# The Scharr convolution of a small vision tower as one product per strip of 32 rows, with the shifted copies read back from device memory

**Trace summary.** The page is one execution under the profiler, slowest core; times in us unless marked ns, Lnnn a source line. Parts: engine busy times, 40 slices in busy tenths (PEclk is TensorE's granted clock), DMA queues, the critical chain, the costliest instruction groups (busy, mean ns, idle before and its releaser), DMA issues. The chain is left out here.

```text
span 545.4 us, 9650 instructions
## 1 busy us (share of the span) xinstructions
PE 438.4 (80%) x3640; PEld 294.7 (54%) x3644; DVE 398.4 (73%) x738; ACT 243.0 (45%) x326; POOL 79.2 (15%) x124
## 2 busy tenths in 40 slices
PE   0768499789999999999999999996995855559654
PEld 0244255557577567757757765774754643324243
DVE  5855815857996998799699789868776265279995
ACT  1033062174457338445733743662473313139562
POOL 6001001010111102020110211101010010003326
PEclk9978679899999999999999999997998885859869
DMA  7705006034215404412440430223040040000004
GB/s 244 244 12 165 2 4 171 1 106 123 68 29 148 118 1 119 136 40 54 122 117 0 117 100 17 77 55 106 1 119 3 1 115 3 1 0 1 0 19 136
DMA packets 42453, 39.48 MB, mean 72 GB/s; under 512 B 5384, under 2 KB 41656, under 8 KB 42424
## 3 DMA queue, kind: packets, MB, share of 16 engines
q1 hardware_dynamic: 42424, 39.09, 25.6%
HBM read 11.36 MB, written 2.10 MB: 25 GB/s over the span
## 5 line engine op out<-in xcount | busy, mean ns | idle before, releaser
L641 DVE TENSOR_REDUCE negm<-score 128x4 f32<-128x1024 f32 x64 | 75.7, 1219 | 18.7 <-PE score L1032 18.1
L853 ACT ACTIVATE pt<-score 128x1024 f32<-128x1024 f32 x64 | 62.0, 1026 | 13.8 <-PE score L1062 13.2
L971 PE MATMUL heads_out<-gpad,band 128*128 128x512 f32 x96 | 52.0, 661 | 18.3 <-DMA halo<-gpad 16.8
L997 PE MATMUL bank<-xt,wqkv 128*128 128x256 f32 x256 | 63.0, 396 | 1.6 <-ACT xt L824 1.6
L997 PEld LDWEIGHTS bank<-xt,wqkv 128*128 128x128 f32 x256 | 48.3, 196 | 14.9 <-issue 7.7
L1032 PE MATMUL score<-ks,qs 96*128 96x256 bf16 x256 | 40.5, 297 | 10.0 <-ACT qp L862 4.1
L468 POOL TENSOR_TENSOR hb<-h,bproj 128x512 f32<-128x512 f32 x16 | 20.3, 1272 | 191.2 <-DVE h L685 132.2
L858 ACT ACTIVATE kp<-kp,small 128x1024 f32<-128x1024 f32 x16 | 18.4, 1149 | 53.3 <-DVE kp L656 53.3
L1062 PE MATMUL score<-qs,ks 99*128 99x256 bf16 x256 | 36.7, 282 | 6.7 <-DMA qs<-mt 5.4
L836 ACT ACTIVATE qkf<-bank,bqk 128x256 f32<-128x256 f32 x64 | 26.7, 468 | 30.6 <-PE bank L997 30.6
L1032 PEld LDWEIGHTS score<-ks,qs 96*128 96x128 bf16 x256 | 24.0, 104 | 26.0 <-DVE negm L641 7.4
(11 more groups left out here) (167 smaller groups left out, 805.3 us busy)
## 6 DMA issues: line engine op xcount, KB each, us to landing
qs<-parts SPq DMA_DIRECT2D x96, 128.0 KB, 2.4
ks<-parts SPq DMA_DIRECT2D x96, 128.0 KB, 2.4
xin<-in_x SPq DMA_DIRECT2D x8, 768.0 KB, 4.9
out_h<-hall SPq DMA_DIRECT2D x8, 256.0 KB, 2.1
wqkv<-in_L_attn_w_qkv SPq DMA_DIRECT2D x1, 768.0 KB, 5.3
wqkv<-in_L_attn_W_qkv SPq DMA_DIRECT2D x1, 768.0 KB, 6.3
kp<-in_L_ffn_w_down SPq DMA_DIRECT2D x1, 704.0 KB, 8.1
pt<-in_L_ffn_w_gate SPq DMA_DIRECT2D x1, 640.0 KB, 6.9
```

The lines of the kernel that those rows point to most:

```text
L641: v.tensor_reduce(negm[0][:, t, n:n + 4], score[g % 2][:, :, :].rearrange("p a (b s) -> p (a b) s", b=2), AX.X, ALU.max, negate=True).then ...
L853: a.activation(pt[:, g % 4].rearrange("p h t s -> p h (t s)"), score[g % 2][:, :, :], ACT.Exp).then_inc(exp_done, 1)
L971: last = mm(edges[:, o, :], band[:, o, dx, :], gpad[:, :, dx:dx + D], start=(dx == 0), stop=(dx == 2))
L997: last = mm(dst[:, c * S:(c + 1) * S], wqkv[L][:, kc, col:col + P], xt[:, kc, :], start=(kc == 0), stop=(kc == KC - 1))
```

**Timings so far.**

| | before |
|---|---|
| median of 3 executions | 544.56 us (544.5 to 551.36) |
| profiled execution: its own time, span of the trace | 547.22 us, 545.4 us |
| PE (TensorE matmul) busy | 438.4 us, 80% of the span |
| PEld (TensorE weight load, overlaps PE) busy | 294.7 us, 54% |
| DVE (VectorE) busy | 398.4 us, 73% |
| ACT (ScalarE) busy | 243.0 us, 45% |
| POOL (GpSimd) busy | 79.2 us, 15% |
| mean busy share of the 16 DMA engines, hardware queue | 25.6%, 39.09 MB |
| mean granted TensorE clock | 0.916 of full speed |

**Task.**

```python
x: (8, 3, 256, 256) float32, scharr: (2, 1, 3, 3) float32

def _L0_tok_ref(x, scharr):
    w = jnp.asarray((0.2989, 0.587, 0.114), dtype=x.dtype)
    gray = jnp.einsum('bchw,c->bhw', x, w)[:, None]
    edges = jax.lax.conv_general_dilated(gray, scharr, window_strides=(1, 1), padding='SAME', ...)
    abs_edges = jnp.sqrt(jnp.square(edges))
    return abs_edges.sum(axis=1) / 2

h = _L0_tok_ref(x, L0_tok_scharr)
h = h + _L0_attn_ref(_layernorm(h, axis=-1), ...)      # softmax attention, 16 heads of 16
h = h + _L0_ffn_ref(_layernorm(h, axis=-1), ...)       # one product with a ternary weight
h = h + _L1_attn_ref(_layernorm(h, axis=-1), ...)      # linear attention, 64 features per head
h = h + _L1_ffn_ref(_layernorm(h, axis=-1), ...)       # gated, quantised to 8 bits over the whole batch
```

**Change tried.**

`band`, `gpad` as an operand of TensorE, and `halo` are replaced. The padded grey image is written by a DMA to a buffer in device memory (`padded`), and five DMAs read it back as `columns`: 102 partitions, being for each strip of 32 image rows the 32 rows at each of the three horizontal shifts, and three shifted copies each of the row above and the row below the strip; the eight strips lie side by side. The convolution of a strip and filter is then one product, with a 102 x 32 weight matrix (`wconv`) and 256 columns, that writes 32 partitions of PSUM: 16 products per image. `edge` shares the memory of `columns`. The factor 0.5 moves from the weights to ScalarE's activation. The read back of an image is issued after the stacking DMAs of the image before it; for image 0 it is issued at once. The loads of the attention weights now follow the read back of image 0, and those of the 8-bit weights come after the load of image 1; `round_weights` on VectorE, and `turn_weights` and its copies on TensorE and ScalarE, come later in the first steps.

```diff
...
 
 
-N_STACK, N_HALO = 16 * 12, 16 * 2
+N_STACK, N_COLS = 16 * 12, 16 * 5
+STRIP = 32
+STRIPS = S // STRIP
+CONV_ROWS = 3 * STRIP + 6
 ROWS_OF_PART = ((0, 3, 5), (1, 4), (2,))
...
 
 
-        taps = sb("taps", [P, 18])
-        band = sb("band", [P, 2, 3, P])
-        halo_w = sb("halo_w", [6, 2, P])
+        taps = sb("taps", [3 * STRIP, 6])
+        wconv = sb("wconv", [CONV_ROWS, 2, STRIP])
+        diagonals = sb("diagonals", [3 * STRIP, 3, STRIP + 2])
+        diagonal = sb("diagonal", [3 * STRIP, STRIP + 2])
         wqkv = [sb(f"wqkv{i}", [P, KC, 3 * D]) for i in range(2)]
...
         xin = sb("xin", [P, CH * T, D])
         gpad = sb("gpad", [P, T, D + 2])
-        halo = sb("halo", [6, T, D])
-        edge = sb("edge", [P, 2, T, D])
-        shift = edge[:].rearrange("p o t d -> p (o t d)")[:, 0:2 * P + 2]
+        columns = sb("columns", [P, STRIPS, D])
+        padded = nc.dram_tensor("padded_gray", (S + 2, D + 2), F32, kind="Internal").ap()
+        edge = columns[:, 0:2 * T].rearrange("p (o t) d -> p o t d", o=2)
+        zeros = columns[0:2].rearrange("p n d -> p (n d)")[:, 0:D + 2]
         h = [sb(f"h{i}", [P, T, D]) for i in range(3)]
...
 
         block = ctx.enter_context(nc.Block())
-        N_CONST, N_TAPS, N_QKV, N_SQUARE, N_MISC, N_PMS = 16, 16 * 5, 16 * 3, (16 * 3, 16 * 2), 16 * 3, 16 * 6
-        BANDS = 20
+        N_CONST, N_TAPS, N_QKV, N_SQUARE, N_MISC, N_PMS = 16, 16 * 7, 16 * 3, (16 * 3, 16 * 2), 16 * 3, 16 * 6
+        BANDS = 6
 
...
                 sp.dma_start(xin[:], x[b].rearrange("c (t p) w -> p (c t) w", p=P)).then_inc(x_in, 16)
 
-            def send_halo(b):
+            def write_padded(b):
 
                 sp.wait_ge(gray_done, b * 2 + 2)
-                for t, row in ((0, gpad[0:1, 1, 0:D]), (1, gpad[P - 1:P, 0, 0:D])):
-                    shifted = bass.AP(row.tensor, row.offset, [list(row.ap[0]), [1, 3], [1, D]])
-                    sp.dma_start(halo[3 * t:3 * t + 3, t, :], shifted).then_inc(halo_in, 16)
+                sp.dma_start(padded[1:S + 1].rearrange("(t p) c -> p t c", p=P), gpad[:]).then_inc(padded_out, 16)
+
+            def read_columns(b):
+
+                sp.wait_ge(padded_out, b * 16 + 16)
+                if first(b):
+                    sp.wait_ge(rows_in, 16)
+                for dx in range(3):
+                    strips = padded[1:S + 1, dx:dx + D].rearrange("(n r) c -> r n c", r=STRIP)
+                    sp.dma_start(columns[STRIP * dx:STRIP * dx + STRIP], strips).then_inc(columns_in, 16)
+                for k in range(2):
+                    edge_row = padded[k * (STRIP + 1):k * (STRIP + 1) + 1, 0:D]
+                    shifted = bass.AP(edge_row.tensor, edge_row.offset,
+                                      [[1, 3], [STRIP * (D + 2), STRIPS], [1, D]])
+                    row = 3 * STRIP + 3 * k
+                    sp.dma_start(columns[row:row + 3], shifted).then_inc(columns_in, 16)
 
...
 
             load_x(0)
-            load(taps[:], scharr.rearrange("(a o) i y x -> a (o i y x)", a=1).to_broadcast([P, 18]), taps_in)
-            sp.wait_ge(halo_zeros, 1)
+            sp.wait_ge(row_zeros, 1)
+            load(padded[0:S + 2:S + 1], zeros, rows_in)
+            for dx in range(3):
+                tap = scharr[:, 0, :, dx]
+                column = bass.AP(tap.tensor, tap.offset, [[0, STRIP], [9, 2], [3, 3]])
+                load_column(taps[STRIP * dx:STRIP * dx + STRIP].rearrange("p (o y) -> p o y", o=2), column, taps_in)
+            sp.wait_ge(taps_zeros, 1)
             for o in range(2):
-                load_column(halo_w[0:3, o, P - 1:P], scharr[o, 0, 2].rearrange("(x a) -> x a", a=1), taps_in)
-                load_column(halo_w[3:6, o, 0:1], scharr[o, 0, 0].rearrange("(x a) -> x a", a=1), taps_in)
-            load_qkv(0, w0, b0)
-            for k, w in enumerate((wg, wu)):
-                load(wn[k][:, 0:MC - 1, :], w[0:(MC - 1) * P].rearrange("(m p) d -> p m d", p=P), w8_in[k])
-                load(wn[k][0:HLAST, MC - 1, :], w[(MC - 1) * P:HID], w8_in[k])
-            load(wdn, wd.rearrange("(c p) n -> p c n", p=P), w8_in[2])
+                for k, (dy, m) in enumerate(((0, 0), (2, STRIP - 1))):
+                    row = 3 * STRIP + 3 * k
+                    load_column(wconv[row:row + 3, o, m:m + 1], scharr[o, 0, dy].rearrange("(x a) -> x a", a=1), taps_in)
 
             def rest_of_weights():
+                for k, w in enumerate((wg, wu)):
+                    load(wn[k][:, 0:MC - 1, :], w[0:(MC - 1) * P].rearrange("(m p) d -> p m d", p=P), w8_in[k])
+                    load(wn[k][0:HLAST, MC - 1, :], w[(MC - 1) * P:HID], w8_in[k])
+                load(wdn, wd.rearrange("(c p) n -> p c n", p=P), w8_in[2])
                 load(wtern[:], wt.rearrange("(c p) n -> p c n", p=P), square_in[0])
...
                         stack_part(i, 1, pi)
                 if here[3]:
-                    send_halo(i + 3)
+                    write_padded(i + 3)
                     if first(i + 3):
-                        rest_of_weights()
+                        read_columns(i + 3)
+                        load_qkv(0, w0, b0)
                 if here[4]:
                     if not first(i + 4):
                         load_x(i + 4)
+                    if here[3] and first(i + 3):
+                        rest_of_weights()
                 if here[2]:
                     for pi in range(PARTS):
                         stack_part(i + 2, 0, pi)
-                    if first(i + 2):
-                        stack_projection()
+                if here[3]:
+                    if not first(i + 3):
+                        read_columns(i + 3)
+                if here[2] and first(i + 2):
+                    stack_projection()
                 if here[0]:
...
             g = nc.gpsimd
 
-            g.memset(halo_w[:], 0.0).then_inc(halo_zeros, 1)
-            g.memset(shift, 0.0).then_inc(shift_set, 1)
+            g.memset(zeros, 0.0).then_inc(row_zeros, 1)
+            g.memset(wconv[:], 0.0).then_inc(taps_zeros, 1)
+            g.memset(diagonals[:], 0.0).then_inc(diagonal_set, 1)
             g.memset(gpad[:], 0.0).then_inc(pad_zeros, 1)
-            g.memset(halo[:], 0.0).then_inc(pad_zeros, 1)
-            pool.wait_ge(shift_set, 1)
-
-            g.affine_select(out=shift, in_=shift, compare_op=ALU.not_equal, fill=1.0, base=P,
-                            pattern=[[-1, 2 * P + 2]], channel_multiplier=1).then_inc(shift_set, 1)
+            pool.wait_ge(diagonal_set, 1)
+
+            g.affine_select(out=diagonals[:], in_=diagonals[:], compare_op=ALU.not_equal, fill=1.0, base=1,
+                            pattern=[[-STRIP, 3], [-1, STRIP + 2]], channel_multiplier=1).then_inc(diagonal_set, 1)
+            pool.wait_ge(diagonal_set, 2)
+            for dx in range(3):
+                rows = slice(STRIP * dx, STRIP * dx + STRIP)
+                g.tensor_copy(diagonal[rows], diagonals[rows, dx, :]).then_inc(diagonal_set, 1)
+                pool.wait_ge(diagonal_set, dx + 3)
             for dst, value in ((ident[:], 0.0), (small[:, 0:2], LN_EPS),
...
             def make_bands():
 
-                dve.wait_ge(shift_set, 2)
+                dve.wait_ge(diagonal_set, 5)
+                dve.wait_ge(taps_zeros, 1)
                 dve.wait_ge(taps_in, N_TAPS)
-
-                v.tensor_scalar(taps[:], taps[:], 0.5, None, ALU.mult).then_inc(bands, 1)
-                v.tensor_scalar(halo_w[:], halo_w[:], 0.5, None, ALU.mult).then_inc(bands, 1)
-                dve.wait_ge(bands, 2)
                 for dy in range(3):
                     for o in range(2):
-                        for dx in range(3):
-                            tap = taps[:, 9 * o + 3 * dy + dx:9 * o + 3 * dy + dx + 1]
-                            mask = shift[:, P - 1 + dy:2 * P - 1 + dy]
-                            if dy == 0:
-                                v.tensor_scalar(band[:, o, dx, :], mask, tap, None, ALU.mult).then_inc(bands, 1)
-                            else:
-                                v.scalar_tensor_tensor(band[:, o, dx, :], mask, tap, band[:, o, dx, :],
-                                                       ALU.mult, ALU.add).then_inc(bands, 1)
-                    dve.wait_ge(bands, 2 + 6 * (dy + 1))
+                        tap = taps[:, 3 * o + dy:3 * o + dy + 1]
+                        band, mask = wconv[0:3 * STRIP, o, :], diagonal[:, dy:dy + STRIP]
+                        if dy == 0:
+                            v.tensor_scalar(band, mask, tap, None, ALU.mult).then_inc(bands, 1)
+                        else:
+                            v.scalar_tensor_tensor(band, mask, tap, band, ALU.mult, ALU.add).then_inc(bands, 1)
+                    dve.wait_ge(bands, 2 * (dy + 1))
 
...
 
                 if first(b):
-                    dve.wait_ge(pad_zeros, 2)
+                    dve.wait_ge(pad_zeros, 1)
+                if later(b):
+                    dve.wait_ge(padded_out, b * 16)
```

(52 more changed lines are left out.)

**Effect.** Run time went up by 11.3%.

The changed kernel takes 610.93 us (606.23 to 615.3, 4 runs) against 547.87 us (544.5 to 551.36, 4 runs) of the kernel before beside it: a ratio of 1.113 (95% interval 1.107 to 1.119), slower by 11%. The forecast was 520 us. The profiled execution has a span of 606.6 us, against 545.4 before.

What follows compares the result with a forecast made beforehand. The prediction took TensorE to set the pace, with VectorE close behind after the change. From 544.6 us it took 24 us for seven images and 2 us at the start, giving 519, stated as 520 us, between 509 and 534.

Steps and rivals of the forecast that it cites:

- The read back of later images has over 20 us of slack.: Column read back of images after the first: claimed to have over 20 us to spare before the convolution.
- TensorE is freed of 4.6 us per image, a step falls by 3.4 us, and seven images give 24 us.: Even stretch: shorter convolution cuts TensorE's work from 45.8 to about 41.2 us; step expected at 43.5 us, 24 us saved overall.
- The cost: New convolution: 32 instructions at 0.067 us each, as in the attention product on L1046, claimed to cost 2.1 us per image.
- The clock, which the forecast took as full throughout.: Even stretch: TensorE counted as busy 48.80 of 50 us at full clock; no clock loss entered the sum.
- The start nets 2 us.: Start of the kernel: tokens some 6 us earlier, but 8-bit weight rounding moves later on VectorE; 2 us net gain.
- The slow case that was named, 552 us,: Strongest way to a slower end: read back delays stacked queries and keys 3 us a step; 552 us, slower given 0.04.
- The other half of the case: Same slow case, at the start: late rounding of the 8-bit weights holds up the first row scores by 8 us.

**Why the prediction was wrong.**

The forecast was 520 us, and the kernel took 611. The main cause: the read back of an image's columns is issued too late, in the one DMA-issuing program behind the twelve copies that stack the bf16 parts of the queries and keys (the stacking copies), and TensorE waits 10.4 us for it in every step. Issued right behind the write instead, with nothing else changed, the kernel took 565 us, 1.027 of the kernel before instead of 1.113. The same displacement in the kernel before, with halo copies of 3 KB in place of a read back of 0.8 MB, made it slower by 12.4%. So the place, not the round trip through device memory, makes most of the loss; 2.7 of the 11.3% are left when it is mended.

**"The read back of later images has over 20 us of slack."** This is the step that failed, and it sets the sign. The forecast took the distance from the grey image (made one step ahead) to the convolution as slack. But a copy starts when its program comes to it. In one step of the changed kernel the write was issued at 194.2 us. The stacking copies ahead of the read back wait for ScalarE to write the first parts until 201.7 and take 7.8 us to issue, so the read was issued at 209.6, and the data were there at 216.4. TensorE was ready at 206.0: at issue, the slack was already -3.6 us. A step is 9.1 us longer (56.0 against 46.9). The wait takes 10.4 us; the convolution with what runs inside it takes 4.1 us, at half clock, against 6.8 us before; together that is 7.7 us more. The other 1.4 us is mostly TensorE's slow clock behind it: from the row scores to the next feed-forward product it takes 4.32 us in this step and 5.06 in the one before, against 3.50 in the kernel before.

**TensorE is freed of 4.6 us per image, a step falls by 3.4 us, and seven images give 24 us.** This step failed too. The cost was right: the 32 instructions take 2.1 us at full clock, as the attention product of the same form did. The gain was nil. Without any read back after image 0 the changed kernel took 1.005 of the kernel before, with a step of 48.0 us. The forecast compared the engines' busy time over a whole step (TensorE 45.8 us, VectorE 40.0 us). In the stretch that the change shortens this says nothing. The trace of the kernel before has this row for the stretch from the convolution's start to the first row scores (behind the length: TensorE, its weight loads, VectorE):

```profile
182.52:189.34 6.82, 6.82 (x24) 2.37 (x23) 6.53 (x13) 2.32 (x3) 2.16 (x3) 1.00 0.57 153
```

VectorE is busy for 6.53 of 6.82 us there. Three chains end together in the kernel before: one step later TensorE is through at 236.19 us; the last stacking copy is issued by 233.04 and lands, by an estimate from the median of 2.4 us, at about 235.4; VectorE frees the second score buffer at 235.37. By these rows, taking 4.6 us from TensorE alone brings about the 0.8 us between. Without the read back it brought 1.4 us: the keys were there 1.9 us after their last copy was issued, and the row scores started 5.39 us after the convolution instead of 6.81. Both followers were shown: in that kernel TensorE waited 2.0 us for the stacked keys; with half of the stacking copies left out as well it waited 2.0 us for VectorE, and the ratio was 1.003. In the kernel before the same omission changed nothing (1.003). The 1.4 us were lost again right behind: from the row scores to the next feed-forward product it took 5.17 us instead of 3.50, most of it by the clock.

**The clock, which the forecast took as full throughout.** In these runs TensorE lost more than the time it waited. Behind the 10.4 us of idle time TensorE's granted clock is 0.50 for 5.7 us; behind 6.2 us of idle time, with the halo copies issued late in the kernel before, 0.51 for 6.2 us; and where it was busy for only 2.35 of 5.39 us, in the kernel without read back, 0.72 over the next 6 us. These are the two levels of 1.2 and 2.4 GHz, and their mixture. Doing each product of the short convolution twice, with no read back, took the ratio from 1.005 to 0.998 and the step from 48.0 to 46.7 us. In one step of each, the row scores came equally soon, and the products behind them took 3.91 us at full clock instead of 5.17: 1.26 us had been lost to the clock. The Trainium skill's page "TensorE: Matmul & The Clock Gate", in its section on oscillation in real kernels, describes a kernel whose compute stretches are shorter than its waits for data and which therefore restarts cold at each one. These traces agree on the slow restart, with 0.50 behind the wait; but here the stretches of work between two waits are over 40 us long, so the clock comes back in each step and is lost again at the next wait.

**The start nets 2 us.** The first image came as forecast: its convolution is read out at 21.73 instead of 26.81 us, 5.1 us earlier (6 were said). But image 1 met the displaced read back too: written at 34.26, read at 45.16, and TensorE waited 14.9 us, so its convolution started 6.3 us later than before. With the read back early it started at 44.11 us, 1.6 us earlier than before, and image 2 was level (89.11 against 89.43 us), so by image 2 the start as a whole has neither gained nor lost. What the later rounding of the 8-bit weights costs by itself was not tested.

**The slow case that was named, 552 us,** had a queue delay of 3 us for the stacked keys. That mechanism is real, but it shows only when the read back is early: its 0.8 MB then shares the DMA engines with the next image and the stack (DMA share 1.01 and 1.13), and TensorE waits 4.9 us for the keys in one step instead of 2.0, on average over four steps 3.8 instead of 2.3. The kernels with the early read back and without any lie 2.1% apart; this wait, and the slow clock behind it, is where their steps were seen to differ. The other half of the case, first row scores held up by 8 us, left nothing by image 2, as said.

What stays open: which of the five read-back copies lands last, and whether the short convolution would pay if the stacking and VectorE's key maxima were both relieved. That was not tried.

**What to carry to other kernels.**

Slack of a copy is counted from where its issuing program really gets to it, with every wait ahead of it in program order, to the moment the reader is ready; a copy whose data are complete early belongs ahead of those whose data are late. The Trainium skill's page "DMA: Bandwidth & Descriptors" says, in "Rules for kernel authors", to issue a DMA early and to wait for it late; here issuing it 12 us after its data were in place cost 8%. Before work is taken off a busy engine, read the stretch where the work stands, not the whole step: if another engine is as busy there, or a copy lands just before, only the small difference is to be had (here 1.4 of 4.6 us), and the idle time that results can cost the clock.

**What the runs showed of the hardware.**

In one step of the kernel before with its halo copies issued late, TensorE was without work for 6.15 us, and its granted clock was 0.51 over the next 6.2 us of continuous work; in one step of the kernel without read back, after a stretch with 2.35 us of work in 5.39 us, the clock was 0.72 on average over the next 6 us. Added useless products (2.1 us per step) made that kernel 0.7% faster, with a granted clock of 1.00 instead of 0.72 behind the same stretch. Float32 products that write 32 partitions each, in four column groups in turn, took 1.07 us for 16 instructions of 256 columns, 0.067 us each, whether 102 or 128 rows are multiplied; full-width float32 products of 256 columns (the attention projection of the kernel before) took 31.0 us for 128 instructions, 0.24 us each. Writing 258 KB to device memory took 2.9 us from issue to landing, and reading 0.8 MB back in five copies took 6.8 us from the first issue to the release of TensorE.
